# Decoder layer: cross-attention queries kept in three planes and stacked with one transfer per head

### What is the reference?

```python
x = x + self_attention(layernorm(x))
# cross attention: 16 heads of 32, S = 1024 queries and 1024 keys
q = (layernorm(x) @ Wq + bq)   # per head: 1024 x 32
k = ctx @ Wk + bk
v = ctx @ Wv + bv
scores = q k^T * 32 ** -0.5
scores = where((s_idx - h_idx) % 4 != 0, -inf, scores)   # head h sees every fourth key
scores = where(key_padding_mask, -inf, scores)
x = x + softmax(scores) v @ Wo + bo
x = x + feed_forward(layernorm(x))
```

### What was edited?

Three planes are kept for the queries. ScalarE writes the rounded queries into planes 0 and 1 with one instruction whose input is read twice, VectorE writes the rest into plane 2, and one transfer moves 32 partitions with three planes to 96 partitions. The keys are stored in DRAM with three planes, by two transfers, and loaded by one. `r_p` grows by 512 elements a partition, `r_inv` by 512, and buffers in them move: `probs` by 512, `r_sb` to behind the three planes. `mask_u8` becomes a view of the `pt` buffer as bytes.

```diff
-STACKED = 16 * 2
+STACKED = 16
+STORED = 16 * 2
+PLANES = 3
...
-            p=2 * S,
+            p=BLK + 2 * S,
...
-            inv=2 * BLK,
+            inv=3 * BLK,
...
-        mask_u8 = sb("mask_u8", STRIDE, KEYS, dt=U8)
+        mask_u8 = bytes_of["pt"][:, 0:S].rearrange("p (r s) -> p r s", s=KEYS)
...
-        probs = view(r_p, 0, 2, S, dt=FP32)
+        probs = view(r_p, BLK, 2, S, dt=FP32)
...
-        q_hl = [view(r, 0, 2, BLK) for r in (r_p, r_inv)]
+        q_hl = [view(r, 0, PLANES, BLK) for r in (r_p, r_inv)]
...
-        r_sb = view(r_p, S, 2, BLK, dt=FP32)
+        r_sb = view(r_p, PLANES * BLK, 2, BLK, dt=FP32)
...
             def stack_keys(r):
 
                 units.left(sp, "ck", r)
-                sp.dma_start(t["keys"][r], k_hl[:, :, :].bitcast(FP32)).then_inc(k_stored[r], 16)
-                sp.wait_ge(k_stored[r], 16)
-                sp.dma_start(k_st[0:2 * HD, r, :, :].bitcast(FP32),
+                sp.dma_start(t["keys"][r, :, 0:2, :], k_hl[:, :, :].bitcast(FP32)).then_inc(k_stored[r], 16)
+                sp.dma_start(t["keys"][r, :, 2, :], k_hl[:, HI, :].bitcast(FP32)).then_inc(k_stored[r], 16)
+                sp.wait_ge(k_stored[r], STORED)
+                sp.dma_start(k_st[0:PLANES * HD, r, :, :].bitcast(FP32),
                              t["keys"][r].rearrange("(j d) h s -> (d h) j s", d=HD)).then_inc(k_loaded[r], 16)
-                sp.dma_start(k_st[2 * HD:3 * HD, r, :, :].bitcast(FP32),
-                             t["keys"][r, :, HI, :].rearrange("(j d) s -> d j s", d=HD)).then_inc(k_loaded[r], 16)
...
             def stack_q(k):
...
-                q = q_hl[n % 2][j * HD:(j + 1) * HD, :, :].bitcast(FP32)
-                sp.dma_start(q_st[0:2 * HD, n % 2, j, :].bitcast(FP32), q[:, HI:HI + 1, :].broadcast_to((HD, 2, BLK))
-                             ).then_inc(q_stacked[n % 2][j], 16)
-                sp.dma_start(q_st[2 * HD:3 * HD, n % 2, j, :].bitcast(FP32), q[:, LO, :]).then_inc(q_stacked[n % 2][j], 16)
+                sp.dma_start(q_st[0:PLANES * HD, n % 2, j, :].bitcast(FP32),
+                             q_hl[n % 2][j * HD:(j + 1) * HD, :, :].bitcast(FP32)).then_inc(q_stacked[n % 2][j], 16)
...
             def cross_q(n):
...
-                nc.scalar.activation(q_hl[n % 2][:, HI, :], units.filled(act, "cq", n), ACT.Identity,
-                                     bias=c_bq[:, n % STRIDE:n % STRIDE + 1]).then_inc(units.s_hi("cq", n), 1)
+                src = units.filled(act, "cq", n)[:, None, :].broadcast_to((P, 2, BLK))
+                nc.scalar.activation(q_hl[n % 2][:, 0:2, :], src, ACT.Identity, bias=c_bq[:, n % STRIDE:n % STRIDE + 1]
+                                     ).then_inc(units.s_hi("cq", n), 1)
...
-                nc.vector.scalar_tensor_tensor(q_hl[n % 2][:, LO, :], units.rounded(dve, "cq", n),
+                nc.vector.scalar_tensor_tensor(q_hl[n % 2][:, 2, :], units.rounded(dve, "cq", n),
                                                c_bq[:, n % STRIDE:n % STRIDE + 1], q_hl[n % 2][:, HI, :].bitcast(FP32),
                                                ALU.add, ALU.subtract).then_inc(units.s_free("cq", n), 1)
```

More of the change, by code:

```diff
@@ L140, in decoder_layer @@
             q=HALF,
-            p=2 * S,
+            p=BLK + 2 * S,
             pt=HALF,
             expert=KC * R + 1 + 2 * OUT,
-            inv=2 * BLK,
+            inv=3 * BLK,
         )
+        with ExitStack() as as_bytes:
+            bytes_of = {n: as_bytes.enter_context(nc.sbuf_tensor(f"u8_{n}", [P, 4 * size], U8)) for n, size in SIZES.items()}
         with ExitStack() as as_float32:
@@ L528, in scores_by_key @@
                 if j % 2 == 0:
-                    pe.wait_ge(mx_in[k // 2 % 4], STACKED * (k // 8 + 1))
+                    pe.wait_ge(mx_in[k // 2 % 4], 2 * STACKED * (k // 8 + 1))
                 for c in range(KT):
@@ L1005, in class_all @@
                 if r >= 1:
-                    act.wait_ge(k_stored[r - 1], 16)
+                    act.wait_ge(k_stored[r - 1], STORED)
                 nc.scalar.activation(k_hl[:, HI, :], src, ACT.Identity, bias=c_bk[:, r:r + 1]
@@ L1037, in cross_q @@
                 if n == 1:
-                    act.wait_ge(k_stored[STRIDE - 1], 16)
+                    act.wait_ge(k_stored[STRIDE - 1], STORED)
                 if n >= 2:
@@ L1051, in max_rows @@
                 if p >= 4:
-                    act.wait_ge(mx_in[p % 4], STACKED * (p // 4))
+                    act.wait_ge(mx_in[p % 4], 2 * STACKED * (p // 4))
                 nc.scalar.copy(mx_rows[0:2 * QT, HI, p % 4, :], units.filled(act, "mx", p)[0:2 * QT, 0:P]
@@ L1621 @@
                for name, v in in_maps[0].items()}
-    tensors["keys"] = nc.dram_tensor("cross_keys", (STRIDE, P, 2, KEYS), FP32, kind="Internal").ap()
+    tensors["keys"] = nc.dram_tensor("cross_keys", (STRIDE, P, PLANES, KEYS), FP32, kind="Internal").ap()
     tensors["out"] = nc.dram_tensor("out", (P, TT, OUT), FP32, kind="ExternalOutput").ap()
```

### Where does the old version spend its time?

How to read it: one execution, slowest core, us unless ns; L and a number is a source line. 1 busy time by engine, 2 the same in 40 slices (tenths; PEclk the granted TensorE clock), 3 DMA queues, 4 the chain that set the end, 5 groups by cost and what they waited for, 6 DMA issues and landing times.

```text
span 376.3 us, 5327 instructions; the slowest of 8 cores (368.6 to 376.3 us)
## 1 busy us (share of the span) xinstructions
PE 360.3 (96%) x1926; PEld 284.1 (75%) x1926; DVE 263.6 (70%) x458; ACT 173.0 (46%) x321; POOL 129.3 (34%) x145
## 2 busy tenths in 40 slices
PE   8899999999999998999679999999999999999995
PEld 7688888988897886756436677447888888887994
DVE  2686655655666468788988848754699996677845
ACT  4589233442335320566536624844236465446610
POOL 4246833000000034364936764321924110000061
PEclk9999999999999999999969999999999999999999
DMA  6960050503206550155222250033010000000013
GB/s 195 320 200 2 9 174 2 175 9 101 80 2 192 158 128 13 44 128 138 64 53 59 66 173 23 2 113 111 12 59 0 3 0 1 2 0 0 2 43 111
DMA packets 12507, 27.89 MB, mean 74 GB/s; under 512 B 2177, under 2 KB 5378, under 8 KB 11074
## 3 DMA queue, kind: packets, MB, share of 16 engines
q1 hardware_dynamic: 12402, 27.17, 24.4%
q0 software_dynamic: 80, 0.39, 0.3%
HBM read 19.04 MB, written 2.10 MB: 56 GB/s over the span
## 4 chain that ended last, share of the span: by engine, by line
PE 79%; DVE 10%; DMA 4%; ACT 3%; issue 2%; POOL 2%; SPq 0%; ACTq 0%; DVEq 0%; POOLq 0%
PE psum L354 48%; PE psum L590 12%; PE psum L483 4%; PE psum L514 3%; DVE cmx L1306 3%; PE psum L533 3%; PE psum L555 2%; PE psum L543 2%; PE psum L362 2%; DMA f_v<-in_s_wqk 2%; DVE zt L1227 2%; DMA wv<-inv 2%; PE psum L373 1%; DVE v L1233 1%; POOL rstd L843 1%
## 5 line engine op out<-in xcount | busy, mean ns | idle before, releaser
L1306 DVE TENSOR_REDUCE cmx<-psum 128x2 f32<-128x512 f32 x64 | 42.5, 683 | 12.9 <-PE psum L514 12.6
L1048 ACT ACTIVATE f_v<-psum 128x512 f32<-128x512 f32 x64 | 34.7, 596 | 25.2 <-PE psum L533 25.2
L1359 DVE SCALAR_TENSOR_TENSOR f_zt<-psum,smalls,f_v 128x512 f32<-128x512 f32 x64 | 43.3, 742 | 0.0
L841 POOL TENSOR_SCALAR rstd<-mv 128x1 f32<-128x1 f32 x24 | 5.9, 246 | 103.7 <-DVE mv L1207 103.2
L868 POOL TENSOR_TENSOR f_pt<-f_v 128x512 f32<-128x512 f32 x24 | 30.9, 1296 | 22.9 <-PE psum L543 16.5
L514 PEld LDWEIGHTS psum<-keys,wv 97*128 97x128 f32 x128 | 22.5, 195 | 21.0 <-issue 15.0
L514 PE MATMUL psum<-keys,wv 97*128 97x256 f32 x128 | 28.1, 306 | 7.1 <-DVE cmx L1306 6.8
L1073 ACT ACTIVATE f_zt<-f_zt 128x1024 f32<-128x1024 f32 x32 | 33.5, 1052 | 1.3 <-DVE f_zt L1359 1.3
L354 PE MATMUL psum<-zt,q 128*128 128x256 f32 (+2 forms) x192 | 34.1, 332 | 0.0
L1066 ACT ACTIVATE f_p<-psum,smalls 128x512 f32<-128x512 f32 x16 | 11.0, 689 | 49.4 <-PE psum L354 49.4
L354 PEld LDWEIGHTS psum<-zt,q 128*128 128x128 f32 x192 | 29.6, 190 | 3.1
(11 more groups left out here) (152 smaller groups left out, 711.6 us busy)
## 6 DMA issues: line engine op xcount, KB each, us to landing
f_cwq<-in_classes SPq DMA_DIRECT2D x4, 1024.0 KB, 5.3
xs<-in_x SPq DMA_DIRECT2D x8, 256.0 KB, 10.3
wv<-p SPq DMA_DIRECT2D x16, 128.0 KB, 2.5
wv<-inv SPq DMA_DIRECT2D x16, 128.0 KB, 2.5
f_v<-in_s_wqk SPq DMA_DIRECT2D x3, 512.0 KB, 7.6
f_wv<-in_s_wvT SPq DMA_DIRECT2D x1, 1024.0 KB, 13.4
cross_keys<-inv SPq DMA_DIRECT2D x4, 256.0 KB, 4.9
keys<-cross_keys SPq DMA_DIRECT2D x4, 256.0 KB, 3.4
```

Source lines behind the costliest of these rows:

```text
L1048: nc.scalar.activation(cpT[:, n % 2, j, c, :], stps[:, c, :], ACT.Exp, scale=cross_scale).then_inc(cp_done, 1)
L1306: nc.vector.tensor_reduce(cmx[:, k // 2 % 4, at:at + 2], sps[:, s, :].rearrange("p (a n) -> p a n", a=2), AX.X, ALU.max).then_inc(cmax_don ...
L1359: nc.vector.scalar_tensor_tensor(diff[:, u % 2, c, :], units.filled(dve, "rec", u, c), b2[:, e, c:c + 1], zf[:, blk, c, :], ALU.add, ALU.s ...
```

### How fast was the old version?

| | |
|---|---|
| median of 3 runs | 375.99 us (375.21 to 394.25) |
| profiled execution | 378.29 us; span of its slowest core (core 5) 376.3 us, cores 368.6 to 376.3 us |
| PE, matmuls | 360.3 us busy (96%) |
| DVE | 263.6 us (70%) |
| ACT | 173.0 us (46%) |
| POOL | 129.3 us (34%) |
| chain that ended last | PE 79%, DVE 10%, DMA 4%, ACT 3%, issue 2%, POOL 2% |
| granted TensorE clock, mean of core 5 | 0.991 |

### What happened to the run time?

New time over old: 1.0151, so slower.

The changed kernel is slower: its time is 1.0151 times that of the kernel before in the first comparison (95% interval 1.0102 to 1.0199) and 1.0098 times (1.0048 to 1.0147) in a repetition with more runs. Over the runs that these comparisons use, the repetition has a median of 380.6 us for the changed kernel; all comparisons of this study together have 375.8 us for the kernel before.

The account below looks back on a forecast made before the run. PE was taken as the bound of cross attention, from about 140 us on. 376.0 - 0.5 (transfers) + 1.0 (ScalarE pass) = 376.5 us, drawn down to 375.6 us by a possibly avoided VectorE stall; range 371.8 to 378.8 us.

Parts of the forecast that it names:

- The forecast of no change beyond 2%: Whole kernel: time stays within 2% of before, chance 0.93; faster by over 2% 0.04, slower by over 2% 0.03.
- the cost of the longer pass: ScalarE's rounded-query pass, about 0.4 us longer, holds PE up 0.2 to 0.4 us in five of eight groups: likely +1 us.
- The upper bound that the prediction named: ScalarE's longer passes ahead of exponentials in five of eight query groups: at most +2 us in all.
- the stall was to become rarer: VectorE's 6.62 us rest of Wo's rows, slowest core: ScalarE's shift may avoid or lengthen it; avoiding brings about 2 us.
- The prediction's strongest way to a slower kernel: Longer ScalarE pass ahead of exponentials in every group, plus a second VectorE stall like the 6.62 us one: 383.2 us.
- the gain of the merged transfer: Query stacking, group 3: four pieces issue sooner than eight, removing PE's 0.50 us wait before the scores at 173.24: -0.5 us.

### Why was the prediction wrong?

**Main cause.** ScalarE now writes the rounded queries twice, 1.12 us in place of 0.69 us, in front of the exponentials that TensorE waits for. With this longer pass alone added to the kernel before, the time was 1.0114 times that of before (1.0068 to 1.0160); with all else of the change but one plane written from the third group on, it was 0.9963 times (0.9912 to 1.0015). The loss has two parts. On the median of the eight cores the longer pass costs 2.3 us, of which the merged transfers give 0.6 us back. And the slowest core stands 5.0 us above the median core on average, for 3.0 us before, as a VectorE stall of 6.7 us on one core, seen in traces of either kernel, seems to come in most executions in place of a few.

**The forecast of no change beyond 2%** held with measured ratios of 1.015 and 1.010, but the time, 380.6 us, lies above the range given (371.8 to 378.8 us), and the likeliest time was put a little below that of before. The kernel is slower beyond its measurement's uncertainty.

**Step that was mis-sized: the cost of the longer pass.** The prediction had the pass grow by 0.4 us, which is right (0.43 us), but counted 0.2 to 0.4 us in five groups and took +1 us as likely, since it saw 0.2 us of idle ScalarE ahead of the exponentials in one group. Ahead of head 8 some cores have such idle time, in the other groups there is none on any core. In the kernel before, the exponentials for head 20, for one, started 0.59 us after a pass of 0.69 us began, with no idle time, and 1.02 us after the longer one. Six groups carry the cost, not five: the pass of the third group lies in front of the very first exponentials and was not counted. On the median core the pass alone cost 2.3 us, and added to the other pieces of the change 2.4 us (373.62 for 371.26 us). The upper bound that the prediction named, +2 us, was too low. The Trainium skill, ScalarE: Activation LUTs, section "Step-by-step: what each stage is for", has one element per cycle and lane, 0.833 ns; by that the 512 further elements are estimated at 0.427 us, and the trace agrees with 0.43 us.

**Step that failed: the stall was to become rarer.** In the kernel before, the slowest core had one VectorE instruction of 6.62 us. The prediction took 0.9 us off its sum (376.5 to 375.6 us), because a shift of ScalarE might avoid that stall, which would bring about 2 us. The shift did the opposite. A slowest core more than 4 us above the median core occurred before in 8 of 36 executions, with the change in 9 of 11, with the longer pass alone in 6 of 10, and with all of the change but the longer pass in 1 of 8. The prediction's strongest way to a slower kernel was a second stall beside the first, for 383.2 us; one stall that comes in most executions was enough. When GpSimd's four bias additions were moved from heads 8 to 11 to heads 3 to 6, so that VectorE no longer takes the rests of Wo's rows beside a long unbroken GpSimd run, the changed kernel took 1.0038 times as long as the kernel before (1.0014 to 1.0062), in place of 1.0098, and its slowest core was never more than 2.2 us above the median core in 6 executions. Between the two kernels that is 0.6% by the ratios and 3.6 us between the medians of the runs compared, 380.6 and 377.0 us, on two chips; the intervals of the ratios overlap, so the price of the stall is known only as some 2 to 4 us. The same additions moved to heads 24 to 27 removed the stall too, but made ScalarE wait for a layer-norm shift there, and the time stayed at 1.0119.

**How the stall works, and what stays open.** The stalled instruction reads both inputs from SBUF. Beside a GpSimd instruction it took up to 1.8 us instead of 0.68 us, and ended 0.55 us after the end of that one GpSimd instruction; in the bad case it took 6.6 to 6.7 us, until 0.55 us after the end of the last GpSimd instruction of a gapless run. The Trainium skill, SBUF — State Buffer, section "Who interferes with whom", says that a VectorE instruction with two SBUF inputs contends with a GpSimd instruction that reads SBUF, and calls the port pair that they share an exclusive lock. The usual 1.8 us agree with a wait for one GpSimd instruction. The 6.7 us, over five GpSimd instructions, go beyond it. The three stalls seen began 0.03, 0.12 and 0.14 us after a GpSimd instruction had started; but others that began 0.01 to 0.15 us after one took only 1.7 to 1.8 us. What decides between the two was not found. The traces do show that the change moves the start towards such a point: the third of the four rests of Wo's rows begins 0.03 to 0.07 us after the start of a GpSimd instruction on six of eight cores of the changed kernel and on one of eight before, where on the others a GpSimd instruction had run for 0.8 us or more or none was running. But only one of the three stalls fell on the third rest, the other two on the second. That the shift of this start made the stall frequent is inferred, not shown.

**Step whose size held and whose reading was wrong: the gain of the merged transfer.** The prediction took 0.5 us for it, from a wait of 0.50 us on one core, and blamed the issues of the queries from 169.05 us on. Those were four pieces, not eight, for heads 14 and 15. The wait ended with a piece for head 13, which was issued at 167.02 us, behind a load of 1 MB issued at 165.99 us, and was on its way for 6.18 us. And it was a wait of the weight loads. The matmuls before ended at 173.17 us and the next began at 173.25 us, so that TensorE's matmuls stood for only 0.08 us on this core. First the transfer, as the chain of waits has it, then two rows of the timeline, each with start and duration:

```profile
167.02 6.18 DMA wv<-inv
```

```profile
170.17 3.00 PE L354 MATMUL psum<-q,cwq 128*128 128x512 f32 x12
...
173.25 0.51 PE L514 MATMUL psum<-keys,wv 97*128 97x256 f32 x2
```

The time was to be gained elsewhere: on five of the other seven cores TensorE stood 0.7 to 2.2 us for transfers in the kernel before. A merged transfer lands no earlier after its issue (3.0 us, where the second of the pair landed 2.8 us after the first was issued), but fewer issues stand before it in the queue. Counted from the first cross scores, the transfer for head 13 is issued at 25.8 us with merged transfers and the short pass, where the last piece was issued at 27.1 to 28.0 us before. It is on its way for 5 to 7.5 us in both, and the scores that need it begin 0.04 us after it lands on six of eight cores before and on one of eight with merged transfers. On the median core the merged transfers gain 0.7 us with the short pass and 0.6 us with the long one.

**Added up.** The prediction had -0.5 us for the transfers, +1.0 us for the pass and -0.9 us for the stall. The runs showed -0.6 us, +2.3 us and +2.0 us, which is the 3.9 us between the means of 376.6 and 380.6 us to within 0.2 us.

### What carries over to other kernels?

Before moving work to an engine because it is mostly idle, look at what follows it there in order. ScalarE was busy for 46% of the time here, and yet almost every 0.43 us added to it reached TensorE, as there was no idle time directly ahead of the next instruction that TensorE waits for. Count every place where the lengthened instruction stands, the first one too. Read a wait on all cores, and take the transfer that ended it by its landing time. And in a program whose time is that of the slowest of eight cores, a rare stall on one core in one trace deserves a price times a chance in both directions: a small shift can make it frequent.

### What did the runs show of the hardware?

- A VectorE instruction of two SBUF inputs can stand for a whole gapless run of GpSimd instructions: 6.71 us for 0.68 us of work, over five instructions of 1.25 to 1.28 us. On core 0 of the same execution it was 1.79 us, until 0.55 us after the one GpSimd instruction that ran when it started; 0.55 us is also the distance at the end of the long stall.
- A transfer of 64 KB that was issued 1.0 us after a load of 1 MB landed 6.18 us after its issue, where the median of these transfers was 2.2 us.
- After TensorE had stood for 4.2 us, the granted clock was 0.71 over the next 8 us, and a head took 6.17 us for 4.43 us; after two waits of 1.1 us, 2.7 us apart, it was 0.81 over 10 us.
- Issue times of a transfer hardly followed its size: 0.58 us for 64 KB, 0.58 us for 128 KB, 0.62 to 0.63 us for 192 KB.
